# A three-layer interaction tower: the first layer's pieces split into rounded high and low parts

**Profiler page.** The page is one execution under the profiler, slowest core; times in us unless marked ns, Lnnn a source line. Parts: engine busy times, 40 slices in busy tenths (PEclk is TensorE's granted clock), DMA queues, the critical chain, the costliest instruction groups (busy, mean ns, idle before and its releaser), DMA issues.

```text
span 1333.0 us, 19476 instructions
## 1 busy us (share of the span) xinstructions
PE 1295.1 (97%) x5200; PEld 968.8 (73%) x5200; DVE 989.9 (74%) x2469; ACT 938.5 (70%) x3330; POOL 980.6 (74%) x871
## 2 busy tenths in 40 slices
PE   1799999999999999999999999999999999999998
PEld 0577777777777777777787777777778777777777
DVE  3678888888628888888835888888882788888880
ACT  1577877777547787787736777778772777777781
POOL 7778888888628888888854888888882688888570
PEclk9999999999999999999999999999999999999999
DMA  5622222212211222222202212222220222221100
GB/s 171 190 68 68 69 68 62 51 49 52 65 40 32 67 69 69 69 68 69 67 4 68 58 45 49 60 66 69 68 69 5 65 69 69 68 63 46 31 1 1
DMA packets 135108, 81.10 MB, mean 61 GB/s; under 512 B 98325, under 2 KB 103509, under 8 KB 134742
## 3 DMA queue, kind: packets, MB, share of 16 engines
q1 hardware_dynamic: 124758, 77.22, 20.4%
q0 software_dynamic: 10240, 2.64, 2.3%
HBM read 73.24 MB, written 3.94 MB: 58 GB/s over the span
## 4 chain that ended last, share of the span: by engine, by line
PE 94%; POOL 2%; SPq 2%; DMA 1%; issue 1%; ACT 0%; DVE 0%; POOLq 0%
PE y_ps L407 22%; PE y_ps L408 22%; PE y_ps L411 22%; PE x_ps L387 14%; PE gram_ps L420 5%; PE y_ps L428 5%; POOL rows L329 2%; PE y_ps L448 1%; PE x_ps L397 1%; SPq L260 1%; PE y_ps L444 1%; PE y_ps L439 1%; DMA blocks<-x0t 1%; SPq L251 0%; PE y_ps L436 0%
## 5 line engine op out<-in xcount | busy, mean ns | idle before, releaser
L547 ACT ACTIVATE sums<-y_ps,x0t 128x128 f32<-128x128 f32 x3072 | 864.1, 388 | 262.8 <-PE y_ps L411 261.0
L346 POOL TENSOR_TENSOR sums<-sums 128x512 f32<-128x512 f32 x512 | 663.3, 1296 | 258.4 <-ACT sums L547 242.3
L634 DVE SCALAR_TENSOR_TENSOR sums<-y_ps,x0t,sums 128x128 f32<-128x128 f32 x2048 | 572.9, 343 | 280.5 <-PE y_ps L411 279.9
L407 PE MATMUL y_ps<-k_hi,x_hi 128*128 128x512 f32 x1280 | 615.4, 481 | 0.8 <-ACT x_hi L521 0.8
L411 PE MATMUL y_ps<-k_hi,x_lo 128*128 128x512 f32 x1280 | 507.4, 396 | 0.0
L408 PE MATMUL y_ps<-k_lo,x_hi 128*128 128x512 f32 x1280 | 507.3, 396 | 0.0
L329 POOL DMA_INDIRECT rows<-in_tables,idx x320 | 310.3, 970 | 59.5 <-issue 50.6
L407 PEld LDWEIGHTS y_ps<-k_hi,x_hi 128*128 128x128 f32 x1280 | 241.3, 189 | 102.9 <-issue 52.7
L408 PEld LDWEIGHTS y_ps<-k_lo,x_hi 128*128 128x128 f32 x1280 | 242.1, 189 | 100.5 <-issue 51.0
L411 PEld LDWEIGHTS y_ps<-k_hi,x_lo 128*128 128x128 f32 x1280 | 241.1, 188 | 57.9 <-DVE x_lo L619 0.4
L644 DVE TENSOR_REDUCE x<-sums 128x128 f32<-128x1024 f32 x128 | 255.5, 1996 | 1.6 <-issue 1.3
(11 more groups left out here) (37 smaller groups left out, 226.1 us busy)
## 6 DMA issues: line engine op xcount, KB each, us to landing
pairs<-x_rows SPq DMA_DIRECT2D x224, 240.0 KB
xa<-x_rows SPq DMA_DIRECT2D x32, 240.0 KB
rows<-in_tables,idx POOLq DMA_INDIRECT x320
blocks<-x0t SPq DMA_DIRECT2D x256, 10.0 KB
x_rows<-rows SPq DMA_DIRECT2D x192, 20.0 KB, 1.7
gram<-in_k_t SPq DMA_DIRECT2D x1, 2560.0 KB, 11.6
k_sb<-in_k_t SPq DMA_DIRECT2D x1, 2560.0 KB
w_sb<-in_w_z SPq DMA_DIRECT2D x1, 768.0 KB
```

The source lines that it names most:

```text
L346: nc.gpsimd.tensor_tensor(sums[:, j % 2, 1], sums[:, j % 2, 1], sums[:, j % 2, place(s)], ALU.add).then_inc(terms_added, 1)
L407: nc.tensor.matmul(ps[:, :], x1_hi[:, g % 2, n], k1_hi[:, k], start=True, stop=False)
L547: ins = nc.scalar.activation(weighted[:, o], y[:, o], ACT.Copy, scale=x0t[:, g % 2, j, m:m + 1])
L634: ins = nc.vector.scalar_tensor_tensor(acc[:, o], y[:, o], x0t[:, g % 2, j, m:m + 1], acc[:, o], ALU.mult, ALU.add)
```

**Old kernel.**

| What | Before |
|---|---|
| Time, median of 3 | 1333.65 us (1332.07 to 1334.53) |
| Profiled execution, its time / its span | 1334.78 us / 1333.0 us |
| TensorE matmul busy | 1295.1 us (97%), 5200 instructions |
| VectorE busy | 989.9 us (74%), 2469 |
| ScalarE busy | 938.5 us (70%), 3330 |
| GpSimd busy | 980.6 us (74%), 871 |
| Chain that ended last, by engine | PE 94% |
| Chain, y_ps matmuls (lines 407, 408, 411) | 22% each |
| Chain, first-layer matmul (line 387) | 14% |
| Start of the first second-layer matmul | 37.49 us |
| Granted TensorE clock, mean | 0.999 |

**Task.**

```python
def _L0_rec_ref(x0, k0, k1, k2):          # x0: (1024, 40, 16), rows looked up in 40 tables
    x, outputs = x0, []
    for k in (k0, k1, k2):                # (128, 40, 40), (128, 128, 40), (128, 128, 40)
        x = jnp.einsum('bhd,bmd,ohm->bod', x, x0, k)
        outputs.append(jnp.sum(x, axis=-1))
    return jnp.concatenate(outputs, axis=1)
e = jnp.stack([tbl_0[ids[:, 0]], ..., tbl_39[ids[:, 39]]], axis=1)
z = _L0_rec_ref(e, L0_rec_k0, L0_rec_k1, L0_rec_k2)
h = jnp.concatenate([z, dense_ctx], axis=1)
h = jnp.maximum(h @ W_top1 + b_top1, 0.0)
h = jnp.maximum(h @ W_top2 + b_top2, 0.0)
return h @ W_top3
```

**Modification.** Each first-layer piece becomes three fp32r matmuls of high and low parts. VectorE writes the product of a piece to a PSUM bank instead of back to its SBUF tile, ScalarE rounds it into `pair_hi`, VectorE subtracts and writes `pair_lo`. The product bank is taken from the rotating banks, of which four are left (in the first group, before they are in use, those four carry the products). The first layer's weights are split in the same way at the start. The order of kinds within a tile and most slot numbers are other ones. The sums are laid out so that the two values of a pair of chunks that belong to one output stand side by side; the weighting operations write with a step of two words, and the reduction reads pairs of neighbouring words. The declarations of the new semaphores are left out here.

```diff
--- before.py
+++ after.py
@@ -53,7 +53,7 @@
-KINDS = "APVPVPPVPV"
+KINDS = "AVPVPPPVPV"
...
@@ -78,24 +78,27 @@
...
-YB = 5
-XA_SLOT = 1
-PAIR_SLOTS = [2, 7, 9, 12, 17, 19, 22]
-P_SLOTS = [7, 12, 14, 17, 22, 24, 27]
-X1_SLOT_SCA, X1_SLOT_VEC, Z0_SLOT_VEC = 30, 34, 37
-SUM_AT = 4
+YB = 4
+XA_SLOT = 0
+X0T_SLOT = 2
+PAIR_SLOTS = [1, 3, 9, 13, 17, 19, 21]
+HI_SLOTS = [2, 6, 10, 16, 18, 20, 22]
+LO_SLOTS = [3, 7, 11, 17, 19, 21, 23]
+P_SLOTS = [8, 13, 18, 22, 23, 26, 27]
+X1_SLOT_SCA, X1_SLOT_VEC, Z0_SLOT_VEC = 30, 33, 37
+SUM_AT = 3
...
-X0T_SLOT = 3
+KEEP_AT = 8
...
-Z2_SLOT = 17
-H1_SLOTS = [18, 19, 20, 21]
-H2_SLOTS = [26, 27]
-OUT_SLOT = 31
+Z2_SLOT = 21
+H1_SLOTS = [22, 23, 24, 25]
+H2_SLOTS = [29, 30]
+OUT_SLOT = 34
...
@@ -120,6 +123,10 @@
...
+IN_TURN = [w for w in MADE if w != ("z2", NQ - 1, 0)]
+TURN = {w: u for u, w in enumerate(IN_TURN)}
 def by_vec(what):
...
@@ -148,7 +155,7 @@
...
-        w0 = sb("w0", [PR, NP, O])
+        w0_hi, w0_lo = sb("w0_hi", [PR, NP, O], f32r), sb("w0_lo", [PR, NP, O], f32r)
...
@@ -161,11 +168,12 @@
...
-        pairs = sb("pairs", [PR, NP, GN])
+        pair_hi, pair_lo = sb("pair_hi", [PR, NP, GN], f32r), sb("pair_lo", [PR, 2, GN], f32r)
...
-        sums = sb("sums", [128, 2, NSUM + NA, MC * O])
+        sums = sb("sums", [128, 2, NSUM + NA, MC // 2, O, 2])
...
@@ -179,9 +187,11 @@
...
+        w0_swapped = raw[0:PR, (M + NP) * O:(M + 2 * NP) * O]
...
+        pair_ps = bank("pair_ps")
...
@@ -221,7 +233,15 @@
...
         def bank_of(what):
-            return y_ps[PLACE[what] % YB]
+            return y_ps[TURN[what] % YB] if what in TURN else pair_ps
+        def product_bank(g, c):
+            return pair_ps if g > 0 else y_ps[c % YB]
+        def term(j, block, r):
+            return sums[:, j % 2, block, r // 2, :, r % 2]
         def wait_taken(engine, what):
...
@@ -239,7 +259,7 @@
             def load_x0(g):
...
-                    sp.wait_ge(x1_made, g)
+                    sp.wait_ge(first_made, g * NP)
...
@@ -248,7 +268,7 @@
...
-                    sp.dma_start(pairs[:, c, :], windows).then_inc(rot_loaded[c], 16)
+                    sp.dma_start(pair_hi[:, c, :].bitcast(f32), windows).then_inc(rot_loaded[c], 16)
             def load_blocks(g):
@@ -271,8 +291,8 @@
...
-            sp.dma_start(w0[:, :, :], k0_pairs).then_inc(w0_loaded, 16)
-            sp.dma_start(w0_raw, k0_swapped.rearrange("p c o -> p (c o)")).then_inc(w0_loaded, 16)
+            sp.dma_start(w0_raw, k0_pairs.rearrange("p c o -> p (c o)")).then_inc(w0_loaded, 16)
+            sp.dma_start(w0_swapped, k0_swapped.rearrange("p c o -> p (c o)")).then_inc(w0_loaded, 16)
...
@@ -343,8 +363,8 @@
...
-                        nc.gpsimd.tensor_tensor(sums[:, j % 2, 1], sums[:, j % 2, 1], sums[:, j % 2, place(s)],
-                                                ALU.add).then_inc(terms_added, 1)
+                        total, more = (sums[:, j % 2, b].rearrange("n h o r -> n (h o r)") for b in (1, place(s)))
+                        nc.gpsimd.tensor_tensor(total, total, more, ALU.add).then_inc(terms_added, 1)
...
@@ -377,16 +397,18 @@
         @block.tensor
         def _(pe):
             def wait_bank(what):
-                if PLACE[what] >= YB:
-                    wait_taken(pe, MADE[PLACE[what] - YB])
+                if what in TURN and TURN[what] >= YB:
+                    wait_taken(pe, IN_TURN[TURN[what] - YB])
             def first_layer(g, c):
...
-                pe.wait_ge(pairs_ready, g * NP + c + 1)
-                ins = nc.tensor.matmul(x1_ps[:, :], w0[:, c, :], pairs[:, c, :], start=c == 0, stop=c == NP - 1)
-                if c == NP - 1:
-                    ins.then_inc(x1_made, 1)
+                pe.wait_ge(pair_hi_ready, g * NP + c + 1)
+                nc.tensor.matmul(x1_ps[:, :], w0_hi[:, c, :], pair_hi[:, c, :], start=c == 0, stop=False)
+                nc.tensor.matmul(x1_ps[:, :], w0_lo[:, c, :], pair_hi[:, c, :], start=False, stop=False)
+                pe.wait_ge(pair_lo_ready, g * NP + c + 1)
+                nc.tensor.matmul(x1_ps[:, :], w0_hi[:, c, :], pair_lo[:, c % 2, :], start=False, stop=c == NP - 1
+                                 ).then_inc(first_made, 1)
             def transpose_x0(g):
@@ -490,7 +512,8 @@
...
-            pe.wait_ge(w0_ready, 1)
+            pe.wait_ge(w0_hi_ready, 1)
+            pe.wait_ge(w0_lo_ready, 1)
...
@@ -517,8 +540,12 @@
         @block.scalar
         def _(act):
             def round_x1(g):
-                act.wait_ge(x1_made, g + 1)
+                act.wait_ge(first_made, (g + 1) * NP)
...
+            def round_pair(g, c):
+                act.wait_ge(pairs_ready, g * NP + c + 1)
+                nc.scalar.activation(pair_hi[:, c, :], product_bank(g, c)[0:PR, :], ACT.Copy).then_inc(pair_hi_ready, 1)
             def keep_xa(g):
...
@@ -538,13 +565,12 @@
             def weight_chunk(g, s):
...
-                weighted = sums[:, j % 2, place(s)]
...
-                    ins = nc.scalar.activation(weighted[:, o], y[:, o], ACT.Copy, scale=x0t[:, g % 2, j, m:m + 1])
+                    ins = nc.scalar.activation(term(j, place(s), r), y[:, o], ACT.Copy, scale=x0t[:, g % 2, j, m:m + 1])
...
             def keep_gram(g, j):
@@ -579,7 +605,9 @@
...
-                    if c == GRAM_AT + 1:
+                    if g + 1 < NG and s in HI_SLOTS:
+                        round_pair(g + 1, HI_SLOTS.index(s))
+                    if c == KEEP_AT:
...
@@ -589,10 +617,14 @@
...
+            act.wait_ge(w0_added, 1)
+            nc.scalar.activation(w0_hi[:, :, :].rearrange("p c o -> p (c o)"), w0_raw, ACT.Copy).then_inc(w0_hi_ready, 1)
...
+            for c in range(NP):
+                round_pair(0, c)
...
@@ -612,7 +644,19 @@
...
-                nc.vector.tensor_tensor(pairs[:, c, :], pairs[:, c, :], xa_ps[0:PR, :], ALU.mult).then_inc(pairs_ready, 1)
+                if g > 1 or (g == 1 and c > 0):
+                    dve.wait_ge(pair_lo_ready, g * NP + c)
+                elif g == 0 and c >= YB:
+                    dve.wait_ge(pair_lo_ready, c - YB + 1)
+                nc.vector.tensor_tensor(product_bank(g, c)[0:PR, :], pair_hi[:, c, :].bitcast(f32), xa_ps[0:PR, :],
+                                        ALU.mult).then_inc(pairs_ready, 1)
+            def low_pair(g, c):
+                if g * NP + c > 1:
+                    dve.wait_ge(first_made, g * NP + c - 1 - (c < 2 and NP % 2))
+                dve.wait_ge(pair_hi_ready, g * NP + c + 1)
+                nc.vector.tensor_tensor(pair_lo[:, c % 2, :], product_bank(g, c)[0:PR, :], pair_hi[:, c, :].bitcast(f32),
+                                        ALU.subtract).then_inc(pair_lo_ready, 1)
             def low_x1(g):
...
@@ -626,13 +670,13 @@
             def add_chunk(g, s):
...
-                acc, y = sums[:, j % 2, 0], bank_of(("y", g, s))
+                y = bank_of(("y", g, s))
...
-                    ins = nc.vector.scalar_tensor_tensor(acc[:, o], y[:, o], x0t[:, g % 2, j, m:m + 1], acc[:, o],
-                                                         ALU.mult, ALU.add)
+                    ins = nc.vector.scalar_tensor_tensor(term(j, 0, r), y[:, o], x0t[:, g % 2, j, m:m + 1],
+                                                         term(j, 0, r), ALU.mult, ALU.add)
...
             def sum_tile(g, j):
@@ -641,14 +685,16 @@
...
-                nc.vector.tensor_reduce(x2[:, j % 2], sums[:, j % 2, 0:NSUM].rearrange("n s (r o) -> n o (s r)", o=O),
-                                        AX.X, ALU.add).then_inc(x2_summed, 1)
+                nc.vector.tensor_reduce(x2[:, j % 2], sums[:, j % 2, 0:NSUM].rearrange("n s h o r -> n o (s h) r"),
+                                        AX.XY, ALU.add).then_inc(x2_summed, 1)
             def group(g):
...
+                    if g + 1 < NG and s in LO_SLOTS:
+                        low_pair(g + 1, LO_SLOTS.index(s))
...
@@ -664,13 +710,19 @@
...
-            nc.vector.tensor_tensor(w0[:, :, :].rearrange("p c o -> p (c o)"),
-                                    w0[:, :, :].rearrange("p c o -> p (c o)"), w0_raw, ALU.add).then_inc(w0_ready, 1)
+            nc.vector.tensor_tensor(w0_raw, w0_raw, w0_swapped, ALU.add).then_inc(w0_added, 1)
+            dve.wait_ge(w0_hi_ready, 1)
+            nc.vector.tensor_tensor(w0_lo[:, :, :].rearrange("p c o -> p (c o)"), w0_raw,
+                                    w0_hi[:, :, :].bitcast(f32).rearrange("p c o -> p (c o)"), ALU.subtract
+                                    ).then_inc(w0_lo_ready, 1)
...
+                if c > 0:
+                    low_pair(0, c - 1)
+            low_pair(0, NP - 1)
...
```

More of the change, by code:

```diff
@@ L199, in cin_tower @@
                                                            sem("late_loaded"))
-        k1_hi_ready, k1_lo_ready, w0_ready = sem("k1_hi_ready"), sem("k1_lo_ready"), sem("w0_ready")
+        k1_hi_ready, k1_lo_ready = sem("k1_hi_ready"), sem("k1_lo_ready")
```

(4 more changed lines are left out.)

**Effect.** Run time went down by 2.2%.

The changed kernel takes 1303.8 us (1303.44 to 1304.51) against 1334.09 us before, a ratio of 0.9777 with a 95% interval of 0.9763 to 0.9791: 30 us faster, 8 us more than forecast and within the range given.

The account below looks back on a forecast made before the run. The prediction took TensorE to bound the kernel: 1333.7 us, minus 35 for cheaper first-layer pieces, plus 12 for waits, plus 2 for the start, gives 1312 us, with a range of 1299 to 1334.

Parts of the forecast that it names:

- What bounds the kernel: Whole run: TensorE bounds the kernel, busy 97% of the span and 94% of the chain that ended last.
- The size of the gain: Steady part, first-layer pieces on TensorE: 217 pieces, each 0.86 us falling to about 0.70 us, 35 us off.
- The waits charged to TensorE: Groups without top layers: three P slots (banks ScalarE reads) in a row, one bank less; 0.4 us a group, plus 12 us.
- The added start: Start of the run: a rounding and a subtraction behind the last piece, VectorE's two operations per piece; plus 2 us.
- The reduction: VectorE's reduction of the sums: with pairs of neighbours 1996 ns falls to 1.1 to 1.4 us, 75 to 115 us back.
- The way to the other side: Reduction stays at 1996 ns: VectorE needs 9.3 us a tile against TensorE's 9.0, time 1345 us; slower given 0.15.

**Why the prediction was right, and the term that was mis-sized.**

**What bounds the kernel.** The forecast said that TensorE sets the end and that the time follows what is taken from it. That held. The changed kernel took 1303.8 us against 1334.1 before. With its three fp32r matmuls put back to one float32 matmul, and all else of the change kept, it took 1337.9 us. With the three matmuls alone put into the kernel before, without low parts and so without the work that makes them, it took 1301.4 us. The main cause of the gain is that a first-layer piece of 120 x 512 costs TensorE three steps of 0.234 us, 0.70 us, where one float32 matmul cost 0.86 us, with TensorE busy 97% of the span before and after.

**The size of the gain.** 217 pieces in the steady part at 0.158 us give 34.3 us. From the first second-layer matmul to the end of the span the kernel before took 1333.0 - 37.49 = 1295.5 us and the changed one 1302.2 - 40.20 = 1262.0 us: 33.5 us less. The forecast of 35 us was right to 1.5 us. In the middle of the run a group took 35.6 us instead of 36.7, and 7 pieces at 0.158 us are that 1.1 us.

**The waits charged to TensorE: the step that failed.** The forecast charged 0.4 us a group, 12 us in all, since ScalarE and VectorE would stand above 90% in groups without top layers, with three slots in a row whose banks ScalarE reads and with one bank less. The loads came out about as forecast (ScalarE 36.2 and VectorE 35.5 us of 40, 90 and 89%), but in those groups nothing was lost: 35.60 us a group, against 35.62 with the three matmuls alone, five banks and no added work. What was lost lies around the three top-layer passes in mid-run, 0.7 us each, about 2 us in all. The charge was 10 us too high, which is why the forecast lay 8 us above the result; the gain and the start came out 1.5 and 0.7 us worse than forecast. A high mean load was taken for a wait. What counts is whether each bank is free when its next slot starts. At the place that was looked at, behind three such slots in a row, the banks came free 1.0 to 1.4 us early with four banks; over all slots of groups without top layers the median was 1.0 us and the tightest case 0.13 us. With the old order of slots, at most two such in a row, the time was the same, 1304.3 us.

**The added start.** Forecast 2 us; the second layer begins at 40.20 us instead of 37.49, 2.7 us later. In the first group VectorE makes a product and a subtraction per piece, one after the other, and the last piece has to pass ScalarE and VectorE again before its last matmul. The kernel with the float32 matmul back, with no gain to hide it, shows this as 3.3 us over the kernel before. With the three matmuls alone the second layer began at 36.85 us, so the added work costs 3.35 us at the start, and the cheaper matmuls give 0.6 of them back.

**The reduction.** The forecast expected that VectorE's reduction of the sums would fall from 1996 ns to between 1.1 and 1.4 us. It took 1212 ns, so 100 us of VectorE's time came back. The forecast had compared 1.95 ns a value for single words read with a step against 1.33 for neighbours; with pairs it is 1.18 ns. So the range held, but the comparison behind it was not a clean one: the row behind the 1.33 reads another memory (`x_ps` in PSUM, while the sums lie in SBUF), and no run reads the sums as one contiguous row. The SBUF page of the Trainium skill (SBUF — State Buffer, section "Door 1: The DMA port swizzle (why `[64,N]` ≈ `[32,N]`)") says that SBUF is read in lines of 16 bytes and needs at least two accesses in a line for the full rate. The runs agree: with single words a step of 512 bytes apart the reduction took 1996 and 2015 ns, with pairs of words 1212 ns; and VectorE's weighting operation, which now writes with a step of two words and so meets each line twice, stayed at 344 ns.

**The way to the other side.** The forecast said that a reduction left at 1996 ns would make VectorE need 9.3 us a tile against 9.0 of TensorE, and the change slower, 1345 us. With the old layout of the sums, and so 2015 ns, the kernel took 1315.9 us, still 18 us faster than before. VectorE was busy 38.6 of 40 us there, which is 8.7 us of a tile of 9.0, so it never became the bound. TensorE's weight loads did wait for banks that VectorE read late, 112 times, as forecast; but a group lost 0.3 us, at four of its 40 slots, and the whole 12 us, not over 30. So the pairs carry 12 us of the result in the sense that without them the added work would have shown, and none as a gain of their own.

**What to carry to other kernels.**

Where one engine is busy 97% of the span, price the change by that engine's step (from start to start in a row of its instructions) times its count, and treat work given to the others as free until a buffer comes back late. Check that by buffers, not by mean load: write down when each bank is free and when its next user starts. Here a bank was free 1.0 us early at the median, and 90% load cost nothing, while rotating three banks instead of four cost about 86 us at the same work. When work is added to an engine near its limit, look in its own rows for what can be laid out more cheaply: the pairs gave VectorE back 100 of the 153 us that the subtractions took, and saved 12 us of the result.

**What the runs showed that was not expected.**

How sharp the edge is. With four banks VectorE at 89% cost nothing in the groups without top layers; with a reduction of 2.0 us instead of 1.2, and VectorE at 96%, the kernel was 12 us slower. Between four banks and three lie about 86 us, while four and five could not be told apart there (35.60 us a group with four and the added work, 35.62 with five and without it). And the busy time of TensorE can hide such losses, since its recorded matmuls overlap (0.40 us each, 0.234 us apart): it read 40.00 us of 40 in the kernel that lost 12 us, and with three banks it was 66 us higher for the same matmuls.
